# Opening the next attention stage inside the end of the last one, and four smaller edits at stage ends

**Trace summary.** How to read it: one execution, slowest core, us unless ns; L and a number is a source line. 1 busy time by engine, 2 the same in 40 slices (tenths; PEclk the granted TensorE clock), 3 DMA queues, 4 the chain that set the end, 5 groups by cost and what they waited for, 6 DMA issues and landing times. The chain is left out here.

```text
span 3450.6 us, 43343 instructions
## 1 busy us (share of the span) xinstructions
PE 2927.7 (85%) x14696; PEld 1653.7 (48%) x14697; DVE 2352.8 (68%) x3835; ACT 1411.6 (41%) x1627; POOL 765.6 (22%) x493
## 2 busy tenths in 40 slices
PE   6723799766999997998998999985999999999986
PEld 4412688656999992232232222222444444444533
DVE  5558466456767766777776777753687787777683
ACT  1110233223555531555555555562344444444331
POOL 2210355502444442011011001001222212122120
PEclk9965899957999996899999999997999999999998
DMA  3110244452333224440441332101011011111011
GB/s 110 54 69 0 74 97 110 55 198 68 77 64 63 59 34 82 69 66 11 75 66 40 50 63 48 29 18 48 13 35 47 11 47 47 35 32 59 8 47 62
DMA packets 123757, 193.31 MB, mean 56 GB/s; under 512 B 36509, under 2 KB 86578, under 8 KB 117168
## 3 DMA queue, kind: packets, MB, share of 16 engines
q1 hardware_dynamic: 96848, 156.66, 17.6%
q0 software_dynamic: 26752, 34.64, 6.2%
HBM read 128.51 MB, written 61.08 MB: 55 GB/s over the span
## 5 line engine op out<-in xcount | busy, mean ns | idle before, releaser
L2063 DVE TENSOR_REDUCE main_neg_max_half<-main_test 128x1 f32<-128x512 f32 x1024 | 655.6, 687 | 208.9 <-PE main_test L1879 204.6
L1985 ACT ACTIVATE main_probs<-main_score 128x1024 f32<-128x1024 f32 x512 | 521.0, 1024 | 370.1 <-PE main_score L1889 367.6
L1879 PE MATMUL main_test<-main_k_stack,main_q_stack 96*128 96x512 bf16 x1024 | 414.6, 407 | 69.6 <-DVE main_neg_max_half L2063 36.5
L2715 DVE TENSOR_REDUCE packed_neg_max_half<-packed_test 128x1 f32<-128x512 f32 x512 | 332.0, 687 | 131.0 <-PE packed_test L2448 125.5
L2595 ACT ACTIVATE packed_probs<-packed_score 128x1024 f32<-128x1024 f32 x256 | 262.6, 1026 | 386.4 <-PE packed_score L2467 383.1
L1879 PEld LDWEIGHTS main_test<-main_k_stack,main_q_stack 96*128 96x128 bf16 x1024 | 99.1, 97 | 531.5 <-DVE main_neg_max_half L2063 469.2
L1889 PE MATMUL main_score<-main_q_stack,main_k_stack 98*128 98x512 bf16 x1024 | 312.0, 388 | 10.6 <-issue 4.6
L1901 PE MATMUL main_acc<-main_probs,main_v 128*32 128x512 f32 x2048 | 281.6, 623 | 12.4 <-DVE main_context L2047 7.1
L2479 PE MATMUL packed_acc<-packed_probs,packed_v 128*64 128x512 f32 x1024 | 260.9, 616 | 0.0
L2448 PE MATMUL packed_test<-packed_k_a,packed_q_a 128*128 128x512 f32 x512 | 204.2, 440 | 40.0 <-DVE packed_neg_max_half L2715 31.5
L2660 POOL TENSOR_TENSOR packed_q_a<-packed_raw_q,packed_q_a 64x1024 fp32r<-64x1024 f32 x32 | 76.4, 2387 | 637.2 <-DVE packed_k_a L2712 589.9
(11 more groups left out here) (400 smaller groups left out, 6126.0 us busy)
## 6 DMA issues: line engine op xcount, KB each, us to landing
keep_ffn_w_raw<-in_l_w SPq DMA_DIRECT2D x16, 1024.0 KB, 7.1
keep_ffn_w_raw<-in_l_w SPq DMA_DIRECT2D x24, 512.0 KB, 4.3
main_q_stack<-scratch_q_parts SPq DMA_DIRECT2D x42, 256.0 KB
main_k_stack<-scratch_k_parts SPq DMA_DIRECT2D x42, 256.0 KB
packed_rden<-scratch_rden SPq DMA_DIRECT2D x32, 256.0 KB, 3.4
scratch_q_parts<-main_parts SPq DMA_DIRECT2D x8, 768.0 KB, 3.8
scratch_k_parts<-main_parts SPq DMA_DIRECT2D x8, 768.0 KB, 5.9
scratch_xn<-linattn_xn SPq DMA_DIRECT2D x4, 1024.0 KB, 6.6
```

Source lines behind the costliest of these rows:

```text
L1879: pe.matmul(take_test()[:, :], q_stack[0:STACK, h, t * P:(t + 1) * P], k_stack[0:STACK, h, chunk_at(chunk)], start=True, stop=True).then_i ...
L1985: act.activation(probs[t % 2][j][:, :], take_unit()[:, :], ACT.Exp).then_inc(unit_used, 1)
L2063: dve.tensor_reduce(neg_max_half[:, x // QC, x % QC:x % QC + 1], take_test()[:, :], AX.X, ALU.max, negate=True).then_inc(test_used, 1)
L2715: dve.tensor_reduce(neg_max_half[:, u // QC, u % QC:u % QC + 1], take_test()[:, :], AX.X, ALU.max, negate=True).then_inc(test_used, 1)
```

**Starting point.**

- median of 3 runs: 3447.51 us
- the profiled execution's own time: 3452.33 us
- its span: 3450.6 us
- mean granted TensorE clock: 0.915
- TensorE busy: 2927.7 us (85%)
- VectorE busy: 2352.8 us (68%)
- ScalarE busy: 1411.6 us (41%)
- GpSimd busy: 765.6 us (22%)
- DMA moved: 193.31 MB, mean 56 GB/s

**Computes.**

```python
xn = _layernorm(x)
x = x + _L0_attn_ref(xn, ...) + _L0_ffn_ref(xn, ...)    # linear attention; 8 experts, each picks 1024 tokens
xn = _layernorm(x)
x = x + _L1_attn_ref(xn, ...) + _L1_ffn_ref(xn, ...)    # below; 8 experts, top 2

# _L0_ffn_ref
top_scores, sel = top_k(softmax(xt @ wg).T, 1024)
routed = xt[sel] * top_scores
out[sel] += (silu(routed @ w1) * (routed @ w3)) @ w2

# _L1_attn_ref
scores = q @ k.T / sqrt(HD) * sigmoid(x @ cg_W + cg_b + (cons_vec @ am_W + am_b))   # 16 heads of 16
ctx = softmax(scores) @ v
ctx = ctx * 0.3 + mha(x, 4 heads of 64) * 0.7            # "causal"
ctx = ctx * (1 - META_W) + mha(ctx, 4 heads of 64) * META_W   # "meta"
return ctx @ Wo + bo
```

**Patch.** Four places are edited. In the gated expert network the blocks that don't exist are no longer listed, gathered, scaled, transposed or split. In the second normalisation TensorE waits for the gate's weights ahead of the gate's matmuls of sequence 0 and no longer ahead of the transposes. Tiles `xT`, the first `q`, `k`, `v` weights, their biases and PSUM's `acc` are shared by `main_attention` and `packed_attentions`; the former loads the latter's first operands in its last turn, and no longer finishes its last head group, which the latter does among its first work. There the clearing of tiles is shared out, in fewer and larger fills. In the last turn GpSimd's queue loads the residual rows, and in the tail VectorE inverts denominators behind its addition.

```diff
@@ expert_ffn_swiglu, GpSimd (ScalarE, TensorE and VectorE are cut in the same way)
-                def one_block(j):
-                    gather(j + 2)
+                def one_block(j, ahead):
+                    if ahead:
+                        gather(j + 2)
...
-                        one_block(e * BLOCKS + k)
+                        one_block(e * BLOCKS + k, not (last and k >= BLOCKS - 2))
...
-                pool.wait_ge(gathered, (EXP * BLOCKS + 2) * 16 * WB)
+                pool.wait_ge(gathered, EXP * BLOCKS * 16 * WB)
@@ second_norm_and_top_two, TensorE
-                pe.wait_ge(weights_in, 16)
-
...
                     pe.wait_ge(xnT_ready, b * 4 + 4)
                     wait(pe, logits_kept, b)
+                    if b == 0:
+                        pe.wait_ge(weights_in, 16)
@@ main_attention, SyncE
+                def load_next():
+
+                    sp.dma_start(xT[:, :, :].rearrange("p c t -> p (c t)"), d["xn2T"][0:P, :]).then_inc(next_in, 16)
+                    for n in "qkv":
+                        sp.dma_start(w[n][:, :, :], halves(d[f"l1_causal_w{n}"])).then_inc(next_in, 16)
+                        sp.dma_start(keep.bias[n][:, 0, :], d[f"l1_causal_bias_{n}"]).then_inc(next_in, 16)
...
                         if g == 0 and not last:
                             load_xT(b + 1)
+                        elif g == 0:
+                            load_next()
...
                 take_turns(sp, turn)
-                take_denominators(BATCH * GROUPS - 1)
-                spread_denominators(BATCH * GROUPS - 1)
-                store_result(BATCH - 1, GROUPS - 1)
-                sp.wait_ge(result_out, BATCH * GROUPS * 16 * GROUP)
+                sp.wait_ge(result_out, (BATCH * GROUPS - 1) * 16 * GROUP)
+                sp.wait_ge(next_in, 16 * 7)
@@ main_attention, VectorE
                 take_turns(dve, turn)
-                take_context(BATCH * GROUPS - 1)
-                invert(BATCH * GROUPS - 1)
-                normalise(BATCH * GROUPS - 1, GROUPS - 1)
@@ packed_attentions, SyncE
                         if h == 3:
+                            if n == 0:
+                                sp.wait_ge(main_result_out, 16 * GROUP)
                             if not now.first:
                                 store_result(n, *now.before)
-                            load_residual(now)
-
-                load_xT(0, 0)
-                for n in "qkv":
-                    sp.dma_start(w[n][:, 0, :, :], halves(d[f"l1_{NAMES[0]}_w{n}"])).then_inc(first_in[n], 16)
-                    sp.dma_start(bias[n][:, 0, :], d[f"l1_{NAMES[0]}_bias_{n}"]).then_inc(first_in[n], 16)
+                            if n < 2 * BATCH - 1:
+                                load_residual(now)
...
+                sp.wait_ge(main_context_ready, 1)
+                sp.dma_start(d["den"], main_context[HD:P:32, :]).then_inc(main_den_out, 16)
...
+                sp.wait_ge(main_den_out, 16)
+                sp.dma_start(main_den[:, :], d["den"].rearrange("j (r n) -> (j r) n", n=GROUP * SEQ // P)).then_inc(main_den_in, 16)
...
+                sp.wait_ge(main_rden_ready, 1)
...
+                sp.wait_ge(main_result_ready, 1)
+                for j in range(GROUP):
...
+                    sp.dma_start(at, main_result[32 * j:32 * j + HD, :]).then_inc(main_result_out, 16)
                 maxima_row(0, 0, plans[0].first_tests.index(("rows", 0, 0)) + 1)
@@ packed_attentions, TensorE
-                pe.wait_ge(xT_in, 16)
...
-                    pe.wait_ge(first_in[unit[0]], 32)
                     project(0, *unit)
                     if unit == ("v", 0):
-                        pe.wait_ge(rows_cleared, 1)
+                        pe.wait_ge(rows_cleared, 2)
@@ packed_attentions, ScalarE
                 act.wait_ge(scale_ready, 1)
-                act.wait_ge(rows_cleared, 1)
@@ packed_attentions, GpSimd
+                    if n == 2 * BATCH - 1:
+                        pool.wait_ge(result_out, n * 16)
+                        pool.dma_start(x1[:, :, :], rows_by_tile(d["x1"])[:, now.sequence * ST:now.sequence * ST + ST, :]).then_inc(last_x1_in, 16)
+                        pool.dma_start(flat(mixed), d["mixedT"][now.sequence * P:now.sequence * P + P, :]).then_inc(last_residual_in, 16)
 
                 pool.memset(ones[:, :], 1.0)
-                pool.drain()
-                pool.wait_ge(rows_cleared, 1)
+                for rows, first in ((HIGH, 0), (LOW, 1)):
+                    pool.drain()
+                    pool.memset(k_b[rows, first:MH:2, :].bitcast(F32), 0.0)
+                    pool.drain()
+                    pool.memset(k_b[rows.start:rows.start + 1, first:MH:2, :].bitcast(F32), 1.0)
+                pool.drain().then_inc(rows_cleared, 1)
@@ packed_attentions, VectorE
-                        if t == Packed.INVERT_AT and has_den:
+                        if t == Packed.INVERT_AT and has_den and not now.tail:
                             invert(number - 2)
...
                             add_late((h - 1) % MH, t + BLOCK, plan.exps(now, s)[1], number - 1)
+                        if t == Packed.INVERT_AT and now.tail:
+                            invert(number - 2)
...
-                dve.wait_ge(first_in["q"], 32)
                 dve.tensor_scalar(bias["q"][:, 0, :], bias["q"][:, 0, :], SCALE, None, ALU.mult).then_inc(scale_ready, 1)
-                for h in range(MH):
-                    for tile, row in ((q_b, 0.0), (k_b, 1.0)):
-                        dve.memset(tile[other(h), h, :].bitcast(F32), 0.0)
-                        dve.drain()
-                        at = other(h).start
-                        dve.memset(tile[at:at + 1, h, :].bitcast(F32), row)
+                dve.tensor_copy(main_context[:, :], acc[:, :]).then_inc(main_context_ready, 1)
+                for rows, first in ((HIGH, 0), (LOW, 1)):
+                    dve.memset(q_b[rows, first:MH:2, :].bitcast(F32), 0.0)
+                dve.memset(rden[:, :], 0.0)
                 dve.drain().then_inc(rows_cleared, 1)
                 counts["test"] = Count(0)
                 high_parts(0, 2)
                 high_parts(1, 2)
+                dve.wait_ge(main_den_in, 16)
+                dve.reciprocal(main_den[:, :], main_den[:, :]).then_inc(main_rden_ready, 1)
                 for x in plans[0].first_tests[:16]:
                     do_test(0, None, *x)
+                dve.wait_ge(main_rden_in, 16 * GROUP)
+                dve.scalar_tensor_tensor(main_result[:, :], main_context[:, :], 1.0 - CAUSAL_W, rden[:, :], ALU.mult, ALU.mult)
+                dve.drain()
+                dve.tensor_scalar(main_result[:, :], main_result[:, :], keep.bias_v[:, GROUPS - 1:GROUPS], None, ALU.add).then_inc(main_result_ready, 1)
```

More of the change, by code:

```diff
@@ L766, in one_block @@
                         act.activation(act_h[t % 2][:, :], up["w1"][t % 2][:, :], ACT.Silu).then_inc(silu_done, 1)
-                        if t == 0:
+                        if t == 0 and ahead:
                             scale(j + 1)
-                    high_rowsT(j + 1)
+                    if ahead:
+                        high_rowsT(j + 1)
                 def high_rowsT(j):
@@ L783, in expert @@
                     for k in range(BLOCKS):
-                        one_block(e * BLOCKS + k)
+                        one_block(e * BLOCKS + k, not (last and k == BLOCKS - 1))
                         if k == 0 and not last:
@@ L802, in transpose, with one_block @@
                     last.then_inc(transposed, 1)
-                def one_block(j, i):
+                def one_block(j, i, ahead):
                     pe.wait_ge(rowsT_ready, j + 1)
@@ L812, in one_block @@
                         last.then_inc(up_done, 1)
-                    transpose(j + 1)
+                    if ahead:
+                        transpose(j + 1)
                     wait(pe, result_ready, FIRST + j)
@@ L825, in expert @@
                     for k in range(BLOCKS):
-                        one_block(e * BLOCKS + k, i)
+                        one_block(e * BLOCKS + k, i, not (last and k == BLOCKS - 1))
                 transpose(0)
@@ L847, in split_rowsT, with one_block @@
                     dve.tensor_tensor(flat(rowsT[1]), turned[:, :], flat(rowsT[0]).bitcast(F32), ALU.subtract).then_inc(rowsT_ready, 1)
-                def one_block(j, lows=None):
+                def one_block(j, ahead, lows=None):
                     wait(dve, down_done, FIRST + j)
@@ L859, in one_block @@
                             low_part(*lows, tuple(raw)[t])
-                    split_rowsT(j + 1)
-                    list_block(j + 2)
+                    if ahead > 0:
+                        split_rowsT(j + 1)
+                    if ahead > 1:
+                        list_block(j + 2)
                     wait(dve, added, FIRST_DMA + j * 16 * WB)
@@ L869, in expert @@
                     for k in range(BLOCKS):
```

(72 more changed lines are left out.)

8 lines of the change are left out of this document (4 added, 4 removed).

**Forecast.** It took serial chains at stage ends, where no engine is full, to set the time. Seam 33, end 5, network 2 and transposes 1.5 sum to 41.5 us, from 3447.5 to 3406 us; range 3395 to 3420.

**After the run.** Run time went down by 0.98%.

The changed kernel took 3415.55 us (median of 4 runs, 3408.47 to 3421.61) beside 3448.6 us for the kernel before (3446.24 to 3452.39). The ratio is 0.9902, with a 95% interval of 0.9881 to 0.9924: 33 us faster, 26 to 41 us by the interval.

A forecast was written before the change was run, and what follows sets the result against it.

The forecast's parts named there:

- the seam: Between the 16-head and 4-head attentions: a serial chain leaves the path, ScalarE starts 37 us earlier, net gain 33 us.
- The returned costs: At the seam: second projection no longer hidden takes back about 2.7 us, deferred normalisation in VectorE's opening maxima 1.5 us.
- The step on the run's end: Last head: VectorE's idle 5.08 us and 3.15 us addition shrink; normalisation's round trip still bounds, so 5 us, not 8.
- The term for the gated network: Expert network's end: last result's scatter no longer stands behind four empty gathers, 2.1 us gained.
- The term for the transposes: Second normalisation: transposes, held until 707.11 for the gate's weights, may start about 1.5 us earlier.
- the rival: Attentions: shorter pauses lower TensorE's granted clock, 2% of 2928 busy us, 58 us more, near 3465 us; slower 0.02.
- the two things that the range allowed for: GpSimd's fills slower than VectorE's, holding back the first maxima, or its queue moving the last residual slowly; range 3395 to 3420.

**Why the prediction was right, and where three of its terms were not.**

**The main cause.** The kernel became 33 us faster (ratio 0.9902, 0.9881 to 0.9924), and the gain is the seam between the 16-head attention and the 4-head attentions. In the traces the time from the last main exponential to the first packed scores fell from 81.2 to 48.9 us, by 32.3 us, and in a second execution of the changed kernel it was 48.9 us again. With the seam alone changed, and the three other places as before, the kernel was 35.5 us faster (30 to 41; 31.4 by the difference of the medians). The prediction gave the seam 33 us.

**Its mechanism held.** The prediction had the last group's round trip, its stores, the weights' loads and the fills in series ahead of ScalarE's first packed activation, and all of them leaving that path, 37 us in all. ScalarE's first packed activation now comes 4.8 us behind the last main matmul in place of 41.7, which is 37 us. Undoing one half at a time showed both halves. With only the fills changed the seam was 70.9 us. With everything changed but the fills it was 63.3 us, and the kernel took 3430.99 us where the full change took 3413.6 us on the same chip. Neither half gives the 32.3 us alone, and together they give 4.1 us more than the sum of 10.3 and 17.9. Part of that surplus can be read: with the weights late, TensorE's first projection came after 22.8 idle us and began at a granted clock of 0.50, the lower level of 1.2 GHz, and took 5.40 us, where after the change it follows 1.0 us behind the last main matmul at a granted clock of 1.00 (2.4 GHz) and takes 3.67:

```profile
2370.68 5.40 PE L2442 MATMUL packed_score<-packed_xT,packed_wq 128*128 128x512 f32 x8 [22.82 <-DMA packed_bias_q<-in_l_causal_bias_q]
```

The slower projection hid behind the fills before and shows when only the fills are gone. And with the old fills the handing over's own copy of 1.22 us stood in VectorE's queue ahead of them, and its fill of 0.91 us behind them.

**The returned costs were about right.** The second projection now shows, with ScalarE waiting 2.25 us for it; its activation comes 3.4 us behind the first's and no longer 1.0, so 2.4 us were given back where the prediction allowed 2.7. The deferred normalisation's two instructions, 1.22 and 0.75 us, did land in VectorE's opening maxima, ahead of the row maxima on which the first scores wait. All that lies between ScalarE's second packed activation and the first scores took 35.5 us before and 37.8 in both executions of the changed kernel, so 2.3 us more, where the prediction allowed 1.5 for the normalisation; the share of the normalisation alone wasn't isolated.

**The step on the run's end failed.** It said that the round trip of the denominators bounds the last head, and that 5 us would be gained. The trace shows 1.9 us (43.6 to 41.7; the unchanged end took 42.6 to 44.3 us in three executions), and what bound it was something else: VectorE's addition of two 8-column denominators took 4.47 us, ending within 0.02 us of GpSimd's 4.94 us addition over the residual rows. The same pairing was in the profile before, where VectorE's ended at 3409.37 and GpSimd's at 3409.34, 3.15 us where the equal instruction of another head took 0.17, and the prediction counted it as a wait that the new order would drop. It only moved. With GpSimd's addition held behind the inversion the small one took 0.16 us and the end 38.1 us, 3.6 us less. The 5 us were there to be had, and standing behind GpSimd took most of them back.

The Trainium skill, "SBUF — State Buffer", section "SBUF: two separate sides", states that a VectorE instruction with two inputs in SBUF contends with a GpSimd instruction that reads SBUF, and that the later one blocks until the first is done. The traces agree: after the change GpSimd started at 3361.10 and VectorE at 3361.59, and they ended at 3366.04 and 3366.06.

**The term for the gated network was mis-sized.** The prediction gave 2.1 us, the four empty gathers ahead of the last scatter. That share came out nearly as read: from the last result copy to the first statistics of the next stage the changed kernel took 20.8 us, in place of 22.6. But the network itself, from its first result copy to its last, also became shorter, 276.2 to 276.8 us in four executions with the edit and 278.5 to 280.7 us in three without. ScalarE had scaled the rows of the absent block between two activations of the last real one, and waited 3.95 us for their gather; without it the last four activations, from start to start, took 8.4 us and not 12.2. About half of that was TensorE's clock: behind the pause its granted clock was 0.51 for 3.5 us (664.0 to 667.5), and in the kernel with the fills alone changed, where the same pause left it at 1.00, the four took 10.4 us. The prediction had looked only behind the last matmul, and not at the empty work queued between the real.

**The term for the transposes was wrong.** It gave 1.5 us for letting them start ahead of the gate's weights. They did start earlier, no longer held by that load. But from the first statistics to the gate's first matmul it is 14.9 us with the edit and 14.6 to 14.9 us without: nothing gained. The last two of ScalarE's four copies of transposed rows stand in its queue behind a square root for the sequence after next, which waits for VectorE's statistics. In the changed kernel ScalarE waited there 2.61 us, where before it had waited 0.92 us. Before:

```profile
710.64 0.30 ACT L1037 ACTIVATE norm_rstd<-norm_mean_var,norm_eps 128x8 f32<-128x8 f32 x1 [0.92 <-DVE norm_mean_var L1122]
```

After:

```profile
701.15 0.60 ACT L1049 ACTIVATE norm_xnT<-norm_bank 128x512 f32<-128x512 f32 x1 [0.26 <-PE norm_bank L1082]
704.36 0.30 ACT L1042 ACTIVATE norm_rstd<-norm_mean_var,norm_eps 128x8 f32<-128x8 f32 x1 [2.61 <-DVE norm_mean_var L1127]
704.57 1.06 ACT L1049 ACTIVATE norm_xnT<-norm_bank 128x512 f32<-128x512 f32 x2
```

**The sum, and the rival.** The changed kernel's 3415.55 us lie inside the stated range of 3395 to 3420, 9.6 us above the 3406 that it forecast. By stages the traces give 32.3 us at the seam, 1.9 us at the end, 1.8 us between network and normalisation and about 3 us in the network: 39 us, against the 41.5 us foretold. The end and the transposes gave 4.6 us less than foretold and the network 3 us more, so part of the nearness is luck. The timed runs say 33 to 34 us, with intervals that reach to 40 and 41, and on one chip the full change (3413.6 us) was no faster than the seam alone (3412.61 us): what the smaller edits are worth was seen in stages of the traces only. What separates 39 from 33 isn't settled; the stages that the edit doesn't touch vary by more, as the next part but one shows. The way to a slower kernel, a lower granted clock through the attentions, did not occur: from the first packed scores to the last exponential the stage took 976.7 us after and 975.7 us before, at a granted clock of 0.99 both times. Nor did the two things that the range allowed for: GpSimd filled 2048 columns in 1.80 us where VectorE took 1.76, and its addition over the last residual rows began 6.5 us behind the issue of their load, where it had been 7.5 us with the load in SyncE's queue.

**What to carry to other kernels.**

Where one stage gives way to the next, look for work of the old one that nobody in the new one needs yet, and put it into the new stage's queues behind what opens it; and count what is in series, as it pays to remove both halves (22.0 us of handing over and 14.4 us of fills, each with the other in place). Look for padding work for items that don't exist where it stands in an in-order queue between two real instructions, and not only behind the last one: here it cost 2 to 4 us between and 1.8 us behind. A tiny instruction with a long duration in the timeline (4.47 us for 8 columns, 0.16 us when undisturbed) was held by something else: find what ended with it, and move that.

**What the runs showed of the hardware.**

One execution differs from another of the same kind by how long TensorE's clock stays down, and most in the 16-head stage, which the change leaves as it was but for its last turn: its first to last exponential took from 935.9 to 950.1 us. One head group of it in the execution with the fills alone changed, and the same group in the second one of the full change, by the windows view (stretch, its length, busy time of each engine, granted clock, DMA share, GB/s):

```profile
1628.26:1682.57 54.31, 48.82 (x258) 13.32 (x257) 44.78 (x72) 32.74 (x32) 0.61 (x1) 1.00 0.62 119
```

```profile
1631.08:1689.81 58.73, 53.35 (x261) 13.86 (x257) 45.07 (x72) 32.74 (x32) 0.61 (x1) 0.91 0.59 110
```

VectorE's, ScalarE's and GpSimd's busy times agree to 0.3 us; TensorE's differs by 4.5 us and the group's length by 4.4 us, at a granted clock of 1.00 against 0.91. In the kernel before the group took 56.54 us at 0.95. That is enough to hide or feign an effect of 4 us in any one execution, and it is why the smaller edits were judged by their stages and not by the whole.
